# First attention: one broadcast product per half for the probabilities, and the last head group written out

**Trace summary.** The page is one execution under the profiler, slowest core; times in us unless marked ns, Lnnn a source line. Parts: engine busy times, 40 slices in busy tenths (PEclk is TensorE's granted clock), DMA queues, the critical chain, the costliest instruction groups (busy, mean ns, idle before and its releaser), DMA issues. The chain is left out here.

```text
span 1608.5 us, 25990 instructions
## 1 busy us (share of the span) xinstructions
PE 1485.9 (92%) x7484; PEld 1233.2 (77%) x7484; DVE 1195.0 (74%) x2342; ACT 839.3 (52%) x1949; POOL 446.3 (28%) x425
## 2 busy tenths in 40 slices
PE   4879999999999999999999996999988999699999
PEld 3657887878878878878788785888766788577777
DVE  7588898798888888887997887222564886878843
ACT  5276476575665664764755754231324887133221
POOL 4322332334143233223332420000005554033300
PEclk9999999999999999999999997999999999899999
DMA  4411310301212112103003103120003442143201
GB/s 167 174 38 42 99 46 20 111 33 57 74 52 76 43 46 85 59 20 109 36 26 105 39 7 111 59 60 17 1 3 106 101 97 68 37 113 106 64 14 40
DMA packets 72637, 102.91 MB, mean 64 GB/s; under 512 B 13648, under 2 KB 39632, under 8 KB 72528
## 3 DMA queue, kind: packets, MB, share of 16 engines
q1 hardware_dynamic: 63920, 84.73, 17.3%
q0 software_dynamic: 2560, 8.39, 1.9%
q10 hardware_dynamic: 6080, 8.98, 1.5%
HBM read 86.15 MB, written 13.83 MB: 62 GB/s over the span
## 5 line engine op out<-in xcount | busy, mean ns | idle before, releaser
L204 DVE SCALAR_TENSOR_TENSOR ncode<-nsign,ncode 128x512 f32<-128x512 bf16 (+1 forms) x462 | 381.0, 825 | 58.7 <-ACT nsign L642 27.8
L642 ACT ACTIVATE nsign<-nnorm 128x512 bf16<-128x512 f32 x480 | 285.9, 626 | 88.3 <-DVE ncode L204 80.4
L1626 PE MATMUL pj<-xT_hi,wT_hi 128*128 128x512 f32 x352 | 141.9, 403 | 15.6 <-DVE wT_lo L1530 7.9
L584 POOL CAST qk_hi<-raw_qk 128x512 fp32r<-128x512 f32 x64 | 46.5, 727 | 387.6 <-PE pj L820 373.2
L1628 PE MATMUL pj<-xT_hi,wT_lo 128*128 128x512 f32 x352 | 138.1, 392 | 0.0
L1627 PE MATMUL pj<-xT_lo,wT_hi 128*128 128x512 f32 x352 | 138.0, 392 | 0.0
L650 ACT ACTIVATE prob<-prob,nmax 128x128 f32<-128x128 f32 x256 | 99.2, 389 | 52.6 <-DVE nmax L747 52.6
L818 PE MATMUL pj<-cT_hi,qk_hi 128*128 128x512 f32 x264 | 110.5, 418 | 0.3 <-ACT V L614 0.2
L773 DVE SCALAR_TENSOR_TENSOR acc<-pj,tg,acc 128x512 f32<-128x512 f32 x128 | 93.2, 744 | 21.2 <-PE pj L820 21.2
L818 PE MATMUL pj<-v_hi,cT_hi 128*128 128x512 f32 x256 | 101.3, 396 | 6.9 <-ACT V L614 6.9
L818 PE MATMUL pj<-xT_hi,qk_hi 128*128 128x512 f32 x264 | 104.3, 395 | 3.0 <-POOLq L594 1.8
(11 more groups left out here) (216 smaller groups left out, 3601.0 us busy)
## 6 DMA issues: line engine op xcount, KB each, us to landing
raw_qk<-in_wqk SPq DMA_DIRECT2D x32, 512.0 KB, 4.5
nraw<-in_nf_src POOLq DMA_DIRECT2D x32, 256.0 KB, 4.1
raw_o<-in_wo SPq DMA_DIRECT2D x32, 256.0 KB, 2.7
raw_v<-in_wv SPq DMA_DIRECT2D x32, 256.0 KB, 4.5
nf_dq<-nraw ACTq DMA_DIRECT2D x32, 256.0 KB, 2.1
raw<-nf_dq SPq DMA_DIRECT2D x32, 256.0 KB, 3.2
raw_first<-in_gq SPq DMA_DIRECT2D x18, 256.0 KB, 2.7
k1d_hi<-k_dram SPq DMA_DIRECT2D x32, 128.0 KB, 2.7
```

What stands on the lines that cost most here:

```text
L204: return dve.scalar_tensor_tensor(code, sign, float(NF4_CODE[k + 1]), code, op0=ALU.min, op1=ALU.max)
L584: pool.tensor_copy(dst, src).then_inc(s_whi, 1)
L642: act.activation(nsign[:, k % 4, :], nnorm[:, c % 2, :], ACT.Sign, bias=-nf4_threshold(lev)).then_inc(s_nsign, 1)
L1626: pe.matmul(bank, hi, M.xT_hi[:, k, half(j)], start=(k == 0), stop=False)
```

**Timings so far.**

| | before |
|---|---|
| median of 3 runs | 1608.96 us (1607.86 to 1610.46) |
| profiled execution | 1610.18 us, its span 1608.5 us |
| TensorE busy (PE) | 1485.9 us, 92% |
| VectorE busy (DVE) | 1195.0 us, 74% |
| ScalarE busy (ACT) | 839.3 us, 52% |
| GpSimd busy (POOL) | 446.3 us, 28% |

**Reference program.**

```python
score = jnp.einsum('bqhd,bkhd->bhqk', h_q, h_k)
score = score + position_bias[None]
score = jnp.where(m, score, -jnp.inf)
score = jax.nn.softmax(score, axis=-1)
score = jnp.where(m, score, 0.0)
attn = jnp.einsum('bhqk,bkhd->bqhd', score, h_v).reshape(b, lq, H * DH)
out = attn @ w_out.T
```

**Modification.** For each head the reciprocals of all eight row sums are taken once, after the exponentials of both halves; then one product of 128x512 with a broadcast scale per half takes the place of four products of 128x128. The loop runs over seven groups; the eighth is written out behind it, without the projections, splits, loads and evacuations that prepare a ninth group. The semaphore counts are adapted.

```diff
+LAST = GROUPS - 1
+SPLITS_LAST = [(m, i) for m, i in SPLITS if m != "v" and i < GH]
+def over_groups(eng, body):
+    with eng.Fori(0, LAST) as g:
+        body(g)
+    body(LAST)
+def is_last(g):
+    return isinstance(g, int) and g == LAST
...
                 def normalize(h):
+                    sums = rsum[:, h % 2, :]
+                    dve.wait_ge(s_exp, nth(2 * GH, g, 2 * h + 1))
+                    dve.reciprocal(sums, sums).then_inc(s_rsum, 1)
+                    dve.wait_ge(s_rsum, nth(2 * GH, g, 2 * h))
+                    dve.tensor_tensor(sums, sums, M.rowany[:, :], ALU.mult).then_inc(s_rsum, 1)
+                    dve.wait_ge(s_rsum, nth(2 * GH, g, 2 * h + 1))
                     for j in range(2):
-                        sums = rsum[:, h % 2, QUAD * j:QUAD * (j + 1)]
-                        dve.wait_ge(s_exp, nth(2 * GH, g, 2 * h + j))
-                        dve.reciprocal(sums, sums).then_inc(s_rsum, 1)
-                        dve.wait_ge(s_rsum, nth(4 * GH, g, 4 * h + 2 * j))
-                        dve.tensor_tensor(sums, sums, M.rowany[:, QUAD * j:QUAD * (j + 1)], ALU.mult).then_inc(s_rsum, 1)
-                        dve.wait_ge(s_rsum, nth(4 * GH, g, 4 * h + 2 * j + 1))
-                        for b in range(QUAD * j, QUAD * (j + 1)):
-                            last = dve.tensor_scalar(prob[:, h % 2, tile(b)], prob[:, h % 2, tile(b)],
-                                                     rsum[:, h % 2, b:b + 1], None, ALU.mult)
-                        last.then_inc(s_prob, 1)
+                        part = prob[:, h % 2, half(j)].rearrange("p (b k) -> p b k", b=QUAD)
+                        scale = rsum[:, h % 2, QUAD * j:QUAD * (j + 1)].unsqueeze(2).broadcast_to([P, QUAD, S])
+                        dve.tensor_tensor(part, part, scale, ALU.mult).then_inc(s_prob, 1)
...
-                project("q", GH, 0, g)
-                project("q", GH, 1, g)
+                if not is_last(g):
+                    project("q", GH, 0, g)
+                if not is_last(g):
+                    project("q", GH, 1, g)
                 transpose_probs(3)
-                project("k", GH, 0, g)
+                if not is_last(g):
+                    project("k", GH, 0, g)
                 weigh_values(3)
-                project("k", GH, 1, g)
+                if not is_last(g):
+                    project("k", GH, 1, g)
                 for t in range(NB):
                     project_out(1, t)
+            over_groups(pe, group)
...
```

More of the change, by code:

```diff
@@ L489, in attention0_phase, with split_done, bank_done @@
     split_at = {u: n for n, u in enumerate(SPLITS)}
+    split_at_last = {u: n for n, u in enumerate(SPLITS_LAST)}
+    def split_done(g, m, i):
+        if is_last(g):
+            return (LAST + 1) * N_SP + split_at_last[m, i] + 1
+        return nth(N_SP, g, split_at[m, i])
+    def bank_done(g, n):
+        skipped = 4 if is_last(g) and n > pj_at["k", GH, 1] else 0
+        return nth(N_PJ, g, n) - skipped
     half = lambda j: slice(j * HALF, (j + 1) * HALF)
@@ L533, in load_qk @@
             def load_qk(g, h):
-                sp.wait_ge(s_wlo, nth(N_SP, g, split_at["k", h - 2] if h > 2 else split_at["k", h + 2] - N_SP))
+                if h > 2:
+                    sp.wait_ge(s_wlo, split_done(g, "k", h - 2))
+                else:
+                    sp.wait_ge(s_wlo, nth(N_SP, g, split_at["k", h + 2] - N_SP))
                 sp.dma_start(raw_qk[:, h % 2, :, :].rearrange("p m n -> p (m n)"), wqk0[g * GH + h]).then_inc(s_raw_qk[h % 2], 16)
             def load_o(g, h):
-                sp.wait_ge(s_wlo, nth(N_SP, g, split_at["o", h - 2] if h >= 2 else split_at["o", h + 2] - N_SP))
+                if h >= 2:
+                    sp.wait_ge(s_wlo, split_done(g, "o", h - 2))
+                else:
+                    sp.wait_ge(s_wlo, nth(N_SP, g, split_at["o", h + 2] - N_SP))
                 sp.dma_start(raw_o[:, h % 2, :], wo0[g * GH + h]).then_inc(s_raw_o[h % 2], 16)
@@ L552, in _, with group @@
             sp.dma_start(nraw[:, GH - 1, 0:NFTAIL], nf4_src[:, tail]).then_inc(s_tin, 16)
-            with sp.Fori(0, GROUPS) as g:
+            def group(g):
                 load_qk(g, 1)
@@ L559, in _ @@
                 load_qk(g, 2)
-                load_v(g, 0)
-                load_v(g, 1)
+                if not is_last(g):
+                    load_v(g, 0)
+                if not is_last(g):
+                    load_v(g, 1)
                 load_qk(g, 3)
@@ L564, in _ @@
                 load_o(g, 3)
-                load_qk(g, GH)
-                load_v(g, 2)
-                load_v(g, 3)
+                if not is_last(g):
+                    load_qk(g, GH)
+                if not is_last(g):
+                    load_v(g, 2)
+                if not is_last(g):
+                    load_v(g, 3)
+            over_groups(sp, group)
             sp.wait_ge(s_ktwice, 16 * 4)
@@ L580, in split @@
                     reader, count = (pj_at[m, i - 1, 1] if i > 1 else pj_at[m, GH, 1] - N_PJ), g * 32 + 16 * (i // 2 + 1)
-                pool.wait_ge(s_pj, nth(N_PJ, g, reader))
+                pool.wait_ge(s_pj, bank_done(g, reader))
                 pool.wait_ge(arrived, count)
@@ L584, in split @@
                 pool.tensor_copy(dst, src).then_inc(s_whi, 1)
-                pool.wait_ge(s_whi, nth(N_SP, g, split_at[m, i]))
+                pool.wait_ge(s_whi, split_done(g, m, i))
                 pool.sem_inc(s_turn, 1)
@@ L594, in _, with group @@
             pool.sem_inc(s_wlo, N_SP)
-            with pool.Fori(0, GROUPS) as g:
-                for n, (m, i) in enumerate(SPLITS):
+            def group(g):
+                for n, (m, i) in enumerate(SPLITS_LAST if is_last(g) else SPLITS):
                     if n < GH:
@@ L599, in _ @@
                     split(g, m, i)
+            over_groups(pool, group)
         @block.scalar
@@ L626, in _, with group @@
             act.dma_start(M.nf4_dq[:, tail], nraw[:, GH - 1, 0:NFTAIL]).then_inc(s_nout[GH - 1], 16)
-            with act.Fori(0, GROUPS) as g:
+            def group(g):
                 level = [0]
@@ L685, in _ @@
                 nf4_signs(1)
-                evacuate("q", GH, 0, g)
+                if not is_last(g):
+                    evacuate("q", GH, 0, g)
                 nf4_signs(2)
-                evacuate("q", GH, 1, g)
+                if not is_last(g):
+                    evacuate("q", GH, 1, g)
                 nf4_signs(1)
                 copy_probT(3)
-                evacuate("k", GH, 0, g)
+                if not is_last(g):
+                    evacuate("k", GH, 0, g)
                 nf4_signs(1)
                 attn_high(3)
-                evacuate("k", GH, 1, g)
+                if not is_last(g):
+                    evacuate("k", GH, 1, g)
                 nf4_signs(N_NF - level[0])
                 nf4_out(GH - 1)
+            over_groups(act, group)
             for c in range(GH):
@@ L702, in _ @@
             for s, n in ((s_oadd, N_O), (s_biased, 2 * GH), (s_max, 2 * GH), (s_prob, 2 * GH),
-                         (s_alo, 2 * GH), (s_nprep, 4 * GH), (s_nlev, N_NF), (s_ndq, GH), (s_rsum, 4 * GH)):
+                         (s_alo, 2 * GH), (s_nprep, 4 * GH), (s_nlev, N_NF), (s_ndq, GH), (s_rsum, 2 * GH)):
                 dve.sem_inc(s, n)
@@ L716, in _, with group @@
             dve.wait_ge(s_tlev, NLEV + 1)
-            with dve.Fori(0, GROUPS) as g:
+            def group(g):
                 level = [0]
@@ L770, in add_out @@
                     n = pj_at["o", pair, t]
-                    dve.wait_ge(s_pj, nth(N_PJ, g, n))
+                    dve.wait_ge(s_pj, bank_done(g, n))
                     dve.wait_ge(s_oadd, nth(N_O, g, o_at["o", pair, t] - NB))
@@ L799, in _ @@
                     nf4_levels(2 if t < 2 else 1 if t < NB - 1 else N_NF - level[0])
+            over_groups(dve, group)
         @block.tensor
@@ L809, in take @@
                 n = pj_at[m, h, j]
-                was = PJ_USES[n - 4]
+                was = PJ_USES[n - (8 if is_last(g) and m == "o" and h == 1 and j < 4 else 4)]
                 if was[0] == "o":
@@ L824, in project @@
                 if j == 0:
-                    pe.wait_ge(s_wlo, nth(N_SP, g, split_at[m, h]))
+                    pe.wait_ge(s_wlo, split_done(g, m, h))
                 mi = "qk".index(m)
@@ L838, in _, with group @@
             pe.sem_inc(s_pj, N_PJ - PRIOR_PJ - 4)
-            with pe.Fori(0, GROUPS) as g:
+            def group(g):
                 def values(b):
@@ L878, in project_out @@
                     if t == 0:
-                        pe.wait_ge(s_wlo, nth(N_SP, g, split_at["o", 2 * pair + 1]))
+                        pe.wait_ge(s_wlo, split_done(g, "o", 2 * pair + 1))
                     pe.wait_ge(s_alo, nth(2 * GH, g, 2 * (2 * pair + 1) + t // QUAD))
```

**After the run.** Run time went down by 1.1%.

The changed kernel takes 1591.39 us (median of four runs, 1590.86 to 1592.11), beside 1609.71 us before on the same chip (1607.86 to 1611.18): 18.3 us less, ratio 0.9887, 95% interval 0.987 to 0.9904. The profiled execution took 1591.25 us, its span is 1589.4 us.

A forecast was written before the change was run, and what follows sets the result against it. The prediction took TensorE, almost without a gap, to bound the first attention, with VectorE nearly as full and setting the end. Sum: 1609 - 4 (shorter waits) - 5 (group eight) = 1600 us, range 1594 to 1608.

The forecast's parts named there:

- The wait shrinks by some 0.5 us a group: 4 us in eight groups.: TensorE's wait of about 3 us for normalised probabilities shrinks because head 0's saving moves head 1 forward; 4 us gained.
- the shorter normalisation of head 0: VectorE's normalisation of head 0, long after its exponentials: 0.6 us saved, as on head 3.
- The first half now waits for four more: Heads 1 and 2: first half waits for four more exponentials, up to 1.6 us, expected to eat the saving there.
- The prediction's rival: Broadcast products beside GpSimd's splits hold TensorE 0.8 us longer at heads 1 and 2: 13 us, ending at 1617; slower: 0.09.
- Group eight, 5 us: Last group, without unread projections, evacuations and six splits: 5 us saved near the end of the first attention.
- VectorE's idle for ScalarE's signs: Near the end of group eight: 3.11 us of VectorE idle, caused by ScalarE's evacuations, claimed to go.
- that for the first output projection: Group eight: VectorE's idle of 2.65 us before the first output projection, of which most was claimed to stay.

**Why the prediction was wrong.**

**The main cause.** The new normalisation alone took the kernel from 1609.64 to 1597.32 us, 12.3 us of the 18.3 us. TensorE has one long idle wait in each group of four heads: ahead of the transposes of head 1 (the heads are numbered 0 to 3), for VectorE's normalised probabilities. The normalisation makes it shorter, in most groups from 2.55 + 0.54 us to 0.72 + 1.02 us, with 0.24 us new at head 2. That pays twice. In that run's profile a group at full clock lasts 109.67 us in the mean instead of 110.43, which is 5.3 us in the seven turns that lead into another group. And the granted clock falls to 1.2 GHz behind this wait in two groups of eight instead of six, at 1.7 us each, which is 6.9 us. Together they make 12.2 us, beside 11.9 us by which the first attention ends earlier in that profile; another 1.2 us of its span lie behind the phase, where nothing was changed. The second part is shown by itself: with spare products in the wait of the unchanged kernel, and no work taken away, the falls at head 1 were gone and the time was 1601.9 us, 8.2 us less. The first is read from the traces.

**"The wait shrinks by some 0.5 us a group: 4 us in eight groups."** This is the prediction's price of the new normalisation, and the step that failed: it put the gain at 4 us, where 12.3 us were measured. It priced the wait by its own length alone. The clock that falls behind it stood in the trace of before, as 0.98 beside the longer groups and 1.00 beside the shorter, and the sum left it out; that is about half of what the normalisation gave. The other half was mis-sized too: about 0.8 us a group instead of 0.5.

**Where the 0.8 us come from.** In the changed kernel groups at full clock are 0.83 us shorter. In the fifth turn, from the end of the group before to the bias of head 1, VectorE needed 41.75 us before (an idle of 1.13 us and 40.62 us) and 38.94 us after: 2.8 us less. Of these 0.75 us are the shorter normalisation of head 0 (2.39 to 1.64 us), which the prediction had at 0.6; 1.13 us are the idle at the head of the group; the rest lies in NF4 steps that run beside GpSimd's splits. From there to the last product of head 1 it needed 6.17 us before and 7.7 us after, 1.5 us more. What is left is 1.3 us, less 0.24 us at head 2 and some 0.2 us elsewhere. How the rest divides among single collisions with GpSimd was not tried.

**"The first half now waits for four more".** The prediction expected that on heads 1 and 2 the first half's product would wait for four more exponentials, and that this would eat the saving there. That was right, and dearer than thought: VectorE's idle ahead of the reciprocals of head 1 went from 0.40 to 1.95 us, and the two products there take 2.68 us beside a split of GpSimd and 1.29 us at head 0. This ate more than that head could save. The prediction's rival, that the broadcast products beside the splits would hold TensorE longer at heads 1 and 2 and make the kernel slower (1617 us), named a cost that is there: 1.5 us of VectorE's time at head 1 in this group. It was not enough to turn the result.

**The idle at the head of the group.** The prediction did not see it. In the seven returns of the loop before, VectorE stood idle for 0.93 to 1.25 us, and its instruction queue fetched five blocks of 8 KB a turn; the shorter loop body (315 instructions for 351, as the programs are built) is not fetched again. Put back, it costs little: with 36 idle instructions more in the changed kernel's loop, fetches and idle returned and the time rose to 1593.07 us, 1.7 us, which the intervals do not tell from nothing. VectorE took up most of the delay where it otherwise stood beside GpSimd. What the idle alone cost in the kernel before was not tried.

**Group eight, 5 us.** Right in size, and partly by luck. Written out alone, with the old normalisation, it gave 5.1 us (1604.54 us). As the prediction said, VectorE's idle for ScalarE's signs went (3.11 us), and that for the first output projection stayed (2.48 us after 2.65). But in the profile the group became 6.8 us shorter (109.73 to 102.90 us; 1.3 us were lost again behind the phase), and 3.9 us of that is VectorE's busy time, 94.51 to 90.58 us for the same work, beside fewer GpSimd splits; the sum had no term for it. TensorE's wait at head 1 of this group went too, from 2.56 + 0.53 us to 0.46 us, with no fall behind it. Against that, TensorE now waits 3.74 us for the low part of the last head, and the clock falls behind this wait (0.57 over 8 us). What each of these is worth by itself was not tried. In the changed kernel, where the new normalisation acts in this group as well, it is 8.6 us shorter; that last wait is 4.05 us there.

**The range.** The predicted range, 1594 to 1608 us, held only shorter or longer waits at one clock. A term for the falls, up to 6 x 1.7 us = 10 us less, would have let the sum of 1600 us reach down to 1590 us; the measured 1591.39 us lies inside that.

**What to carry to other kernels.**

Where TensorE is nearly full and waits at the same place in each turn, compare turns of the loop: if their lengths differ and the longer ones show a lower granted clock, the wait costs its own length and the slow stretch behind it, and both go with it. A saving on the engine that releases the wait counts only as far as nothing between takes it up; the same 1 us at the head of the group was worth 0.2 us at the wait. Try the wait with spare products before the engine in front of it is rebuilt: here that alone gave 8.2 us.

**What the runs showed of the hardware that was not expected.**

- An idle wait of 1.92 to 2.56 us, and one of 0.54 us behind four short transposes, with TensorE busy on both sides, were followed by a stretch at 1.2 GHz in six of eight groups; waits of 0.72 to 0.92 and 1.02 us in two of the seven groups that have them in the changed kernel; one wait of 2.37 us (VectorE delayed just ahead of head 1; 3.38 us in the first turn) in four of seven; waits of at most 0.54 us (the long one filled with products) in none of eight. Which of equal waits are followed by a fall was not settled.
- VectorE's loop of 351 instructions was fetched again in each turn, at about 1 us of idle; bodies of 315 to 318 instructions were not, nor was TensorE's of 575. The Trainium skill, page "Runtime: NRT & Kernel Launch", section "Instruction fetch mechanics", says that a taken branch to a target outside the fetched pages stalls for a fetch; the traces agree, with 0.93 to 1.25 us of idle and blocks of 8 KB.
- A 128x512 product with a broadcast scale took 0.69 us alone and 0.957 us in the mean of the 64 here: 20 took 1.0 to 1.8 us, each of them beside a GpSimd split.
